# The next tile's gate projection between the product with the state and the heads' products

## What was changed

The gate projection is taken out of `prepare` into a function `project_gate`, together with its wait for `hT_ready` where i is 0. In the slots it is now called, with the three-way wait that stood before `prepare`, right behind `from_state(a)` and ahead of `from_chunk(a)`. Ahead of the first slot it is called in front of `prepare(first, False)`. Nothing else is changed; the other engines' programs are the same.

```diff
--- before.py
+++ after.py
@@ -278,13 +278,15 @@
                     mm = nc.tensor.matmul(INTER[:, o * n:(o + 1) * n], of[:, :], flat, start=True, stop=True)
                 mm.then_inc(S["cum_done"], 1)
 
-            def prepare(a, begun=True):
+            def project_gate(a):
                 if a.i == 0:
                     pe.wait_ge(S["hT_ready"], a.steps())
                     pe.sem_inc(passed["pe"], 1)
                 for k in range(KC):
                     mm = nc.tensor.matmul(GATE[:, :], hT[a.q][:, k, a.i, :], w_in[a.l][:, k, 0:DIN], start=(k == 0), stop=(k == KC - 1))
                 mm.then_inc(S["z_done"], 1)
+
+            def prepare(a, begun=True):
                 if a.i == 0:
                     pe.wait_ge(S["chunk_act"], a.chunks(CHUNKS - 1))
                     pe.wait_ge(S["bc_placed"], a.steps() * PLACED)
@@ -366,6 +368,7 @@
             project_x(first, 3, HI)
             sum_decays(first)
             pe.wait_ge(S["chunk_in"], 3)
+            project_gate(first)
             prepare(first, False)
             pe.wait_ge(S["chunk_in"], 5)
             pe.wait_ge(S["factors_ready"], 1)
@@ -393,6 +396,14 @@
                         pe.wait_ge(S["y1_ready"], a.slots(-1))
                     pe.sem_inc(passed["pe"], 1)
                     from_state(a)
+
+                    if a.i == 1:
+                        pe.wait_ge(S["hT_ready"], ahead.steps())
+                    elif a.i == 2:
+                        pe.wait_ge(S["chunk_in"], ahead.chunks(2))
+                    else:
+                        pe.wait_ge(S["z_gated"], a.slots())
+                    project_gate(to_come)
                     from_chunk(a)
                     if drain:
                         project_out(before)
@@ -408,13 +419,6 @@
                         sum_decays(ahead)
                         project_x(ahead, 2, HI)
                         project_x(ahead, 3, LO)
-
-                    if a.i == 1:
-                        pe.wait_ge(S["hT_ready"], ahead.steps())
-                    elif a.i == 2:
-                        pe.wait_ge(S["chunk_in"], ahead.chunks(2))
-                    else:
-                        pe.wait_ge(S["z_gated"], a.slots())
                     prepare(to_come, drain)
                     if a.i == 1:
                         pe.wait_ge(S["chunk_in"], ahead.chunks(1))
```

## The program it belongs to

```python
def _mamba2_block(h, wi, cw, cb, dtb, a_log, d_skip, nw, wo):
    B, L, _ = h.shape
    zxbcdt = jnp.einsum('blc,pc->blp', h, wi)
    z = zxbcdt[..., :D_INNER]
    xBC = zxbcdt[..., D_INNER:D_INNER + CONV_DIM]
    dt = jax.nn.softplus(zxbcdt[..., -NHEADS:] + dtb)
    xBC = jax.lax.conv_general_dilated(xBC.swapaxes(1, 2), cw, window_strides=(1,), padding=[(D_CONV - 1, 0)], ...)
    xBC = jax.nn.silu((xBC + cb[None, :, None]).swapaxes(1, 2))
    ...
    A = -jnp.exp(a_log)
    dA = jnp.exp(dt * A)

    def step(s, inp):
        dA_t, dt_t, x_t, B_t, C_t = inp
        s = s * dA_t[:, :, None, None] + (dt_t[:, :, None] * x_t)[..., None] * B_t[:, None, None, :]
        y = jnp.einsum('bhps,bs->bhp', s, C_t)
        return (s, y)
    ...
    y = y.reshape(B, L, D_INNER) * jax.nn.silu(z)
    y = y * jax.lax.rsqrt(jnp.mean(y * y, axis=-1, keepdims=True) + EPS) * nw
    return jnp.einsum('bld,cd->blc', y, wo)
```

## The kernel as it stood

| what | value |
| --- | --- |
| median time of the runs | 5096.24 us |
| profiled execution, its own time | 5097.06 us |
| profiled execution, span in the profile | 5095.2 us |
| TensorE busy in the span | 4147.1 us (81%) |
| VectorE busy | 3069.2 us (60%) |
| mean granted TensorE clock | 0.879 |
| gate projection, L286 | x516, 251.9 us, mean 612 ns |
| heads' products, L335 | x2048, 289.7 us, idle before them 68.3 us |
| window 1037.50:1041.00 us (TensorE) | 3.50 us busy of 3.50, granted clock 0.50 |
| window 320:2200 us (TensorE) | 1774.12 us busy of 1880, granted clock 0.95 |

### Profiler output for the unedited kernel

The page is one execution under the profiler, slowest core; times in us unless marked ns, Lnnn a source line. Parts: engine busy times, 40 slices in busy tenths (PEclk is TensorE's granted clock), DMA queues, the critical chain, the costliest instruction groups (busy, mean ns, idle before and its releaser), DMA issues. The chain is left out here.

```text
span 5095.2 us, 53454 instructions
## 1 busy us (share of the span) xinstructions
PE 4147.1 (81%) x16373; PEld 2594.5 (51%) x16373; DVE 3069.2 (60%) x4585; ACT 1338.3 (26%) x2497; POOL 1932.6 (38%) x1382
## 2 busy tenths in 40 slices
PE   6999999999999998899968422204888849999999
PEld 3555555555555555466655221102444426666666
DVE  5666676767676767444454799996777722221222
ACT  3444444444444444122212000000000012222222
POOL 3555555555555555000000289825787500000000
PEclk9999999999999999899977655556898969999999
DMA  3000000000000000111000100010001100000000
GB/s 99 5 5 5 5 5 5 5 7 5 5 5 5 5 5 5 40 37 45 29 7 0 66 17 0 0 8 5 7 7 7 5 34 9 12 8 8 8 8 12
DMA packets 91648, 71.14 MB, mean 14 GB/s; under 512 B 34327, under 2 KB 85339, under 8 KB 90971
## 3 DMA queue, kind: packets, MB, share of 16 engines
q1 hardware_dynamic: 80090, 65.10, 4.4%
q0 software_dynamic: 11264, 2.91, 1.0%
HBM read 49.88 MB, written 9.44 MB: 12 GB/s over the span
## 5 line engine op out<-in xcount | busy, mean ns | idle before, releaser
L1929 PE MATMUL se_b<-se_spread,se_is_lane 128*128 128x512 f32 (+1 forms) x1056 | 465.6, 581 | 115.7 <-DVE se_spread L1852 115.7
L2217 DVE SCALAR_TENSOR_TENSOR m_z<-m_by,m_gate_in,m_z 128x256 f32<-128x256 f32 x256 | 123.9, 484 | 672.9 <-PE m_by L2129 672.9
L620 POOL TENSOR_TENSOR x_skip<-x_tok,d_half 128x512 f32<-128x512 f32 x129 | 163.9, 1270 | 793.6 <-ACT x_tok L514 793.6
L2120 PE MATMUL m_bh<-m_tokT,gs_w 128*128 128x512 f32 x1024 | 453.7, 596 | 0.0
L2129 PE MATMUL m_by<-gs_w,m_hid 128*128 128x256 f32 x2048 | 452.6, 379 | 0.0
L2129 PEld LDWEIGHTS m_by<-gs_w,m_hid 128*128 128x128 f32 x2048 | 386.7, 190 | 65.2 <-issue 15.3
L741 DVE SCALAR_TENSOR_TENSOR x_act<-raw,cw,x_act 128x512 f32<-128x512 f32 x396 | 383.0, 968 | 9.3
L1929 PEld LDWEIGHTS se_b<-se_spread,se_is_lane 128*128 128x128 f32 x1056 | 204.0, 207 | 309.0 <-issue 309.0
L335 PEld LDWEIGHTS bank<-x_dt,mix 128*128 128x128 f32 x2048 | 272.5, 214 | 168.0 <-issue 168.0
L335 PE MATMUL bank<-x_dt,mix 128*128 128x64 f32 x2048 | 289.7, 302 | 68.3 <-issue 68.3
L269 PE MATMUL bank<-hT,w_in 128*128 128x512 f32 x660 | 308.0, 606 | 5.5 <-DVE z_gate L756 4.8
(11 more groups left out here) (335 smaller groups left out, 7870.3 us busy)
## 6 DMA issues: line engine op xcount, KB each, us to landing
m_w<-in_W SPq DMA_DIRECT2D x32, 512.0 KB, 4.3
bc_act<-bc SPq DMA_DIRECT2D x132, 64.0 KB, 2.1
X<-in_x SPq DMA_DIRECT2D x8, 1024.0 KB, 11.0
out<-X SPq DMA_DIRECT2D x16, 512.0 KB
gs_edge<-in_edges SPq DMA_DIRECT2D x1, 4096.0 KB
te_b_word<-in_edges SPq DMA_DIRECT2D x1, 4096.0 KB, 22.5
gs_w<-in_W SPq DMA_DIRECT2D x8, 512.0 KB
se_src_row<-gs_src_rows,se_src_at POOLq DMA_INDIRECT x176
```

The source lines that it names most:

```text
L1929: mm = nc.tensor.matmul(bank[i][:, 0:w], is_lane[u][:, c, :], row[:, o:o + w], start=False, stop=False, skip_group_check=True)
L2120: mm = nc.tensor.matmul(bank_h[g % 2][:, :], w1[:, e, k, m * P:(m + 1) * P], tokT[:, k, :], start=(k == 0), stop=(k == KC - 1))
```

## A guess before measuring

In the state-space slots TensorE was taken as close to full, with VectorE's `mix` ending last once a step. Clock gain of 38 us less 22 us of new wait gave -16 us, about 5080 us, range 5015 to 5130 us.

## Timing with the edit

The kernel needs nearly the same time, 0.41% less.

The kernel takes 5074.35 us, median of 5 runs (5070.52 to 5075.53), against 5096.24 us (5090.08 to 5097.88, 5 runs): 0.9959 of the time before, with a 95% interval of 0.9947 to 0.9972. The profiled execution took 5074.7 us, its span is 5072.9 us. That is 22 us less, and 20 of them lie in the state-space slots: from the first heads' products to the end of the slots it was 1957.1 us and is 1937.5 us.

A forecast was written before the change was run, and what follows sets the result against it.

The forecast's parts named there:

- two terms: State-space slots: a gain of 38 us from TensorE's clock and a loss of 22 us from waiting for bank GATE.
- The clock wins something: half of 2.4 us a step, 38 us: Output and gate projections behind slot 3's wait: half their 2.4 us low-clock loss is regained, 1.2 x 32 = 38 us.
- A new wait in slot 2 for the bank GATE, about 0.9 us, of which 22 us were counted: Slot 2: TensorE waits about 0.9 us until GATE is free; 0.7 us a step counted, 22 us lost.
- The wait ahead of the heads' products is not won, since `mix` comes later, too; most of the idle time stays, in smaller pieces: Slot 3: `mix` comes later by about the work put in front, so most of 68.3 us idle time stays.
- Slower at 5125 us if the clock falls as often, only elsewhere: Slots: clock falls elsewhere, slot 2's wait delays VectorE's convolutions 0.9 us a step: 5096 + 29 us; chance of slower 0.34.
- 4950 us if the idle time is really filled and the clock stays up: Slots: idle time ahead of the heads' products and the clock loss both vanish, 68 + 77 us; no separate chance given.

## Afterwards

### Why the prediction came out right, with two terms too small

The forecast was 5080 us, slightly faster, with a range of 5015 to 5130 us; it is 5074 us. The main cause of the gain is TensorE's clock, which took 80.8 us of busy time out of the slots; the main cause of its being so small is new waits, 61.2 us more of idle time. That the forecast came within 6 us is luck: both terms were too small.

- *The clock wins something: half of 2.4 us a step, 38 us.* The mechanism was right and the size was half. In the slots the granted clock went from 0.95 to 1.00 and TensorE's busy time fell by 80.8 us, so the whole loss came back (2.4 x 32 = 77 us). That 77 is so near 81 is in part chance: the 2.4 us left out the heads' products, which took 3.04 us behind the long wait and 2.00 us one slot later, and it was read in a step with a wait of 2.54 us, while half of the steps had some 1.2 us. That the clock alone is worth much of this was shown by filling the idle time ahead of slot 3's heads' products with a needless product: 5040 us, 56 us less than before, with no useful work moved. The Trainium skill, "TensorE: Matmul & The Clock Gate", section "A second HAM failure mode: psum-queue depth-cycling", tells of a kernel in which short idle times between groups of matmuls make the clock swing between its two levels. The trace before agrees: the output projection behind a wait of 2.54 us took 3.73 us, at a granted clock of 0.50 (the lower level), and 1.95 us one slot later. The trace after does not: it has more of such short waits, 151.0 us in all, and the granted clock is 1.00.
- *A new wait in slot 2 for the bank GATE, about 0.9 us, of which 22 us were counted.* It is 0.97 us in the step shown and 30.8 us in all, and with the move in slot 2 left out the kernel took 5048 us, 26 us less. The term was too small, and it was the only new wait in the sum. All of TensorE's idle time in the slots rose by 61.2 us: the decay spans wait 50.7 us (8.2 before), the last chunk projection of slot 1 26.4 us (4.8 before), and the two products with B, which need the bank MISC free, 39 us (0.2 before). So the sum of -38 + 22 = -16 us stands beside a measured -81 + 61 = -20 us in the slots: both terms were too small, each by about 40 us, and their errors cancelled.
- *The wait ahead of the heads' products is not won, since `mix` comes later, too; most of the idle time stays, in smaller pieces.* The heads' products themselves no longer wait at all, but the idle time came back elsewhere, and more of it. The reason given, that as many gate projections lie on TensorE's way round to the next chunk projections as before, holds for slots 3 and 1 and fails for slot 2. With slot 3 alone moved, which takes one gate projection off that way, the kernel took 4994 us, 102 us less than before; adding slot 1 brought it to 5043 us, 49 us back. But with slot 2 alone moved it took 5090 us, where the reasoning asked for 5150 us or more: from VectorE's first convolution to `mix` it stayed 25.5 us, though a later convolution now waited 0.8 us for its chunk, and the granted clock rose to 0.97. The move in slot 0 leaves that number as it was and, added to slot 3's, still cost 23 us, 14 of them in a wait for the bank MISC.
- *Slower at 5125 us if the clock falls as often, only elsewhere.* It did not: the granted clock was 1.00 in the slots, with waits of 1.3 us at most. *4950 us if the idle time is really filled and the clock stays up.* The change does not do that, but slot 3's part of it nearly does (4994 us). Slots 0, 1 and 2 give back 80 of those 102 us.

Open is how slots 0 and 1 interact: alone beside slot 3 they cost 23 and 49 us, together 54, and no run separates the shares.

### What to carry to other kernels

Move work into an engine's idle time only in the place where it is idle. The same move in the other places puts the work ahead of products that release other engines, takes the cover from waits that it had hidden, and here gave back 80 of 102 us. Price an idle time by what runs behind it as well: if the granted clock falls there, the time lost afterwards can be as long as the idle time itself. Here the wait ahead of the heads' products was 68.3 us, and TensorE's busy time fell by 80.8 us when the clock stayed up.

### What had not been expected of the hardware

Less idle time is not what kept the clock up. TensorE stood idle for 89.8 us of the slots before, at a mean granted clock of 0.95, and for 151.0 us after, at 1.00; the longest single waits were 2.5 and 1.3 us. But the length of a single wait does not decide it either. Before, a wait of 1.21 us was also followed by a fall:

```profile
...
358.08 2.53 PE L335 MATMUL bank<-x_dt,mix 128*128 128x64 f32 x16 [1.21 <-issue]
360.40 3.10 PE L326 MATMUL bank<-w_out,yT 128*128 128x256 f32 x8
...
```

With the gate projection moved in slot 2 alone, two waits of 1.50 us at the same place, one tile position apart, were followed by granted clocks of 0.53 and 1.00. What decides it stays open.

A product whose result is thrown away, put into the long wait, made the kernel 56 us faster.
